# Bf16 products with no reader, new step orders, a split gate broadcast and a halved last normalisation in an attention and mixture-of-experts layer

**Profile.** The page is one execution under the profiler, slowest core; times in us unless marked ns, Lnnn a source line. Parts: engine busy times, 40 slices in busy tenths (PEclk is TensorE's granted clock), DMA queues, the critical chain, the costliest instruction groups (busy, mean ns, idle before and its releaser), DMA issues.

```text
span 383.4 us, 11755 instructions
## 1 busy us (share of the span) xinstructions
PE 326.1 (85%) x4512; PEld 254.3 (66%) x4512; DVE 237.5 (62%) x616; ACT 259.1 (68%) x387; POOL 208.4 (54%) x208
## 2 busy tenths in 40 slices
PE   3485567989999998999899999999999987979991
PEld 1454455767766877787777786777678865865670
DVE  0156528844787388756986589649864894636232
ACT  2826168867887787968886978788878883462231
POOL 5147313756269735875378727872687369441221
PEclk9987569999999999999999999999999998999997
DMA  6701010910175114721191029201731064000001
GB/s 162 265 27 30 13 44 23 213 47 3 56 164 103 46 55 103 147 55 55 53 197 27 27 58 215 58 27 57 170 69 35 2 149 78 19 10 0 0 2 55
DMA packets 21977, 27.99 MB, mean 73 GB/s; under 512 B 2304, under 2 KB 11200, under 8 KB 21952
## 3 DMA queue, kind: packets, MB, share of 16 engines
q1 hardware_dynamic: 21952, 27.63, 30.4%
HBM read 23.47 MB, written 2.33 MB: 67 GB/s over the span
## 4 chain that ended last, share of the span: by engine, by line
PE 61%; DVE 12%; ACT 9%; issue 8%; POOL 4%; DMA 3%; SPq 1%; ACTq 0%; DVEq 0%; POOLq 0%
PE pd L763 11%; PE sc L820 10%; PE pu L713 5%; PE pg L713 4%; PE bank L840 3%; PE pg L715 3%; PE pg L714 3%; PE pu L714 3%; PE pu L715 3%; DVE rt L608 3%; ACT x L538 2%; PE m L803 2%; PE m L863 2%; PE bank L844 2%; PE m L791 2%
## 5 line engine op out<-in xcount | busy, mean ns | idle before, releaser
L423 POOL TENSOR_TENSOR hid<-hid,gate_rows 128x512 f32<-128x512 f32 x60 | 76.4, 1292 | 48.3 <-ACT gate_rows L453 24.8
L632 DVE TENSOR_TENSOR hid<-ga,pu 128x512 f32<-128x512 f32 (+1 forms) x72 | 49.0, 680 | 45.8 <-PE pu L715 40.8
L406 POOL TENSOR_TENSOR sf<-sf,mx 128x512 f32<-128x512 f32 x32 | 36.3, 1133 | 71.0 <-DVE mx L652 70.0
L464 ACT ACTIVATE ga<-pg 128x512 f32<-128x512 f32 (+1 forms) x72 | 43.1, 598 | 38.8 <-PE pg L715 37.7
L763 PEld LDWEIGHTS pd<-wd,hid 128*128 128x128 f32 x512 | 63.5, 191 | 5.7 <-issue 1.7
L820 PE MATMUL sc<-k_groups,q_heads 128*128 128x256 f32 (+1 forms) x256 | 63.6, 394 | 3.8 <-DVE sf L648 3.6
L763 PE MATMUL pd<-wd,hid 128*128 128x128 f32 x512 | 65.2, 276 | 0.0
L413 POOL TENSOR_TENSOR p_prev<-pt,alibi_prev 128x512 f32<-128x512 f32 x32 | 53.0, 1658 | 11.6 <-DVE pt L658 11.6
L820 PEld LDWEIGHTS sc<-k_groups,q_heads 128*128 128x128 f32 x256 | 47.6, 199 | 11.8 <-issue 5.0
L713 PE MATMUL pg<-xh,wg_hi 128*128 128x512 f32 (+1 forms) x72 | 36.6, 508 | 6.1 <-DVE xl L685 3.2
L464 ACT ACT_TABLE_LOAD x29 | 37.2, 1283 | 0.5
(11 more groups left out here) (88 smaller groups left out, 581.3 us busy)
## 6 DMA issues: line engine op xcount, KB each, us to landing
gate_rows<-gates_scratch SPq DMA_DIRECT2D x28, 512.0 KB, 7.9
xtin<-in_xt SPq DMA_DIRECT2D x8, 256.0 KB, 4.5
xtv<-in_xt SPq DMA_DIRECT2D x8, 256.0 KB, 2.7
xin<-in_x SPq DMA_DIRECT2D x8, 256.0 KB, 3.1
out<-ob SPq DMA_DIRECT2D x8, 256.0 KB, 2.3
k_groups<-k SPq DMA_DIRECT2D x28, 64.0 KB, 2.0
hid<-in_w_gate SPq DMA_DIRECT2D x1, 552.0 KB, 5.8
hid<-in_w_up SPq DMA_DIRECT2D x1, 544.0 KB, 6.0
```

The costliest lines, as they stand in the source:

```text
L406: pool.tensor_tensor(flat, flat, mx[:, t % 2, :].rearrange("p (a w) -> p a w", w=1) .broadcast_to([128, G * SBT, W]), ALU.subtract).then_i ...
L423: pool.tensor_tensor(hid[:, j, :], hid[:, j, :], gate_rows[:, j - 1, :], ALU.mult).then_inc(gated, 1)
L464: act.activation(ga[0:rows, j % 3, :], pg[0:rows, :], ACT.Silu).then_inc(silu_out, 1)
L632: dve.tensor_tensor(hid[0:rows, j, :], ga[0:rows, j % 3, :], pu[0:rows, :], ALU.mult).then_inc(hid_done, 1)
```

**Timings so far.**

| | us |
|---|---|
| Time before, median of 3 (range) | 387.02 (386.8 to 387.97) |
| The profiled execution: time / span | 385.38 / 383.4 |
| Busy over the span: PE, PEld, ACT, DVE, POOL | 326.1, 254.3, 259.1, 237.5, 208.4 |
| Fill: start of the span to the end of the first x1 transposes on TensorE | 0 to 52.24 |
| Between: from there to the last sequence's xl on VectorE | 52.24 to 338.36 |
| Drain: from there to the end of the span | 338.36 to 383.4 |

**Reference program.**

```python
x = L0_attn_x                                  # (8, 512, 128), float32
x = _layernorm(x + _L0_attn_ref(x, ...))       # 16 heads of 8, window 32, ALiBi, causal
x = _layernorm(x + _L0_ffn_ref(x, ...))
...
router_logits = jax.nn.sigmoid(x @ gate_w + gate_b)
expert_values, expert_indices = jax.lax.top_k(router_logits, k=2)
expert_values = expert_values / jnp.sum(expert_values, axis=-1, keepdims=True)
hg = jnp.einsum('bsd,edi->bsei', x, experts_wg)
hu = jnp.einsum('bsd,edi->bsei', x, experts_wu)
all_outputs = jnp.einsum('bsei,eid->bsed', jax.nn.silu(hg) * hu, experts_wd)
...
return x + _mlp(x, shared_wg, shared_wu, shared_wd) + expert_weighted
```

**Change tried.** Before the first load has come, TensorE multiplies ones by ones in bf16, eight times, and again four times at each "warm" step of FILL, into the PSUM bank of the down products, which nothing reads then. The input of the first sequence is loaded ahead of the weights of q, k and v. The first sequence's score tiles alternate between two places in PSUM, its k and v are moved by VectorE instead of ScalarE, and ScalarE runs one small exp ahead of its first work. The router's last step makes both gates of all four tiles with two operations on broadcast operands, where it had eight small ones. For the last sequence the gates are laid out twice, cut into a rounded part and the rest, and spread by one fp32r product of 48 rows for each block, where it had a float32 product of 16 rows. The last norm runs in halves on VectorE with one operation of GpSimd for each half, and is stored in halves. The orders in all three tables are new.

```diff
-    PE=[("scores", 0), ("gate_w", 0), ("down", 5), ("up", 0), ("logits_t",), ("scores", 1), ("down", 6),
-        ("gate_w", 1), ("down", 7), ("down", 8), ("gates_t",), ("gate_w", 2), ("up", 1), ("scores", 2),
-        ("gate_w", 3), ("up", 2), ("pv", 0), ("scores", 3), ("gate_w", 4), ("up", 3), ("qk",), ("gate_w", 5),
-        ("pv", 1), ("down", 0), ("down", 1), ("pv", 2), ("up", 4), ("gate_w", 6), ("pv", 3), ("up", 5),
-        ("heads_t",), ("up", 6), ("proj",), ("gate_w", 7), ("down", 2), ("down", 3), ("v",), ("gate_w", 8),
-        ("up", 7), ("down", 4), ("up", 8), ("x1_t",)],
+    PE=[("scores", 0), ("gate_w", 0), ("down", 5), ("logits_t",), ("down", 6), ("scores", 1), ("up", 0),
+        ("gate_w", 1), ("down", 7), ("down", 8), ("gates_t",), ("gate_w", 2), ("scores", 2), ("qk",), ("up", 1),
+        ("pv", 0), ("gate_w", 3), ("scores", 3), ("up", 2), ("down", 0), ("gate_w", 4), ("pv", 1), ("up", 3),
+        ("gate_w", 5), ("pv", 2), ("down", 1), ("up", 4), ("down", 2), ("pv", 3), ("gate_w", 6), ("heads_t",),
+        ("up", 5), ("proj",), ("gate_w", 7), ("up", 6), ("v",), ("gate_w", 8), ("down", 3), ("up", 7), ("down", 4),
+        ("up", 8), ("x1_t",)],
...
 FILL = dict(
-    PE=[("scores", 0), ("scores", 1), ("qk",), ("scores", 2), ("scores", 3), ("pv", 0), ("pv", 1), ("pv", 2),
-        ("pv", 3), ("heads_t",), ("proj",), ("v",), ("x1_t",)],
-    ACT=[("scores", 0), ("weights", 0), ("scores", 1), ("exp", 0), ("scores", 2), ("exp", 1), ("scores", 3),
-        ("exp", 2), ("q", 0), ("q", 1), ("exp", 3), ("k",), ("q", 2), ("weights", 1), ("q", 3), ("heads_t",),
-        ("v", 0), ("x1",), ("v", 1), ("v", 2), ("x1_t",), ("v", 3)],
-    DVE=[("scores", 0), ("scores", 1), ("exp", 0), ("scores", 2), ("exp", 1), ("scores", 3), ("pv", 0), ("exp", 2),
-        ("exp", 3), ("pv", 1), ("proj",), ("weights", 0), ("weights", 1), ("x1_t",)],
-    POOL=[("scores", 0), ("scores", 1), ("exp", 0), ("scores", 2), ("exp", 1), ("scores", 3), ("exp", 2),
-        ("exp", 3), ("xb",), ("proj",)],
+    PE=[("scores", 0), ("scores", 1), ("scores", 2), ("warm", 0), ("scores", 3), ("qk",), ("warm", 1), ("pv", 0),
+        ("pv", 1), ("warm", 2), ("pv", 2), ("warm", 3), ("pv", 3), ("heads_t",), ("warm", 4), ("proj",), ("v",),
+        ("warm", 5), ("warm", 6), ("warm", 7), ("x1_t",)],
+    ACT=[("scores", 0), ("scores", 1), ("exp", 0), ("exp", 1), ("scores", 2), ("scores", 3), ("k",), ("exp", 2),
+        ("q", 1), ("exp", 3), ("q", 2), ("q", 0), ("weights", 0), ("q", 3), ("weights", 1), ("heads_t",), ("v", 0),
+        ("x1",), ("x1_t",), ("v", 1), ("v", 2), ("v", 3)],
+    DVE=[("scores", 0), ("k",), ("scores", 1), ("v", 0), ("exp", 0), ("v", 1), ("exp", 1), ("scores", 2), ("v", 2),
+        ("scores", 3), ("pv", 0), ("exp", 2), ("exp", 3), ("pv", 1), ("weights", 0), ("proj",), ("weights", 1),
+        ("v", 3), ("x1_t",)],
+    POOL=[("scores", 0), ("scores", 1), ("exp", 0), ("exp", 1), ("scores", 2), ("scores", 3), ("exp", 2),
+        ("exp", 3), ("proj",), ("xb",)],
 )
 DRAIN = dict(
-    PE=[("gate_w", 0), ("down", 5), ("logits_t",), ("gate_w", 1), ("down", 6), ("down", 7), ("down", 8), ("up", 0),
-        ("gate_w", 2), ("gate_w", 3), ("gates_t",), ("up", 1), ("spread", 1), ("spread", 2), ("up", 2),
-        ("gate_w", 4), ("down", 0), ("spread", 3), ("gate_w", 5), ("up", 3), ("down", 1), ("spread", 4), ("up", 4),
-        ("gate_w", 6), ("spread", 5), ("up", 5), ("down", 2), ("gate_w", 7), ("up", 6), ("spread", 6),
-        ("gate_w", 8), ("up", 7), ("down", 3), ("down", 4), ("up", 8), ("spread", 7), ("spread", 8)],
+    PE=[("down", 5), ("gate_w", 0), ("down", 6), ("logits_t",), ("up", 0), ("down", 7), ("down", 8), ("gate_w", 1),
+        ("gate_w", 2), ("gates_t",), ("gate_w", 3), ("up", 1), ("down", 0), ("spread", 1), ("spread", 2),
+        ("spread", 3), ("up", 2), ("spread", 4), ("gate_w", 4), ("up", 3), ("spread", 5), ("down", 1), ("up", 4),
+        ("gate_w", 5), ("down", 2), ("spread", 6), ("up", 5), ("gate_w", 6), ("spread", 7), ("up", 6),
+        ("gate_w", 7), ("spread", 8), ("up", 7), ("gate_w", 8), ("down", 3), ("up", 8), ("down", 4)],
...
+        gate_up = pb("gate_up", [128, 2, N])
+        pg, pu = gate_up[:, 0, :], gate_up[:, 1, :]
+        sc_alt = gate_up[:, :, :].rearrange("p a (s g w) -> p (a s) g w", g=G, w=2 * W)
...
+        def scores_psum(b, t):
+
+            return sc_alt if is_first(b) and t % 2 else sc
...
-            for dst, src in ((wqkv[:, :], wqkv_t), (bqkv[:, :], qkv_b), (head_rows[:, :], heads_in)):
-                sp.dma_start(dst, src).then_inc(qkv_in, 16)
...
+            sp.dma_start(wqkv[:, :], wqkv_t).then_inc(w_in, 16)
+            sp.dma_start(bqkv[:, :], qkv_b).then_inc(qkv_in, 16)
+            sp.dma_start(head_rows[:, :], heads_in).then_inc(qkv_in, 16)
...
-            store(B - 1)
-            sp.wait_ge(out_dma, 16 * B)
+            for half in range(2):
+                sp.wait_ge(ob_done, B + half)
+                apart(sp)
+                r = slice(256 * half, 256 * (half + 1))
+                sp.dma_start(out[B - 1, r, :].rearrange("(t p) d -> p t d", p=128),
+                             ob[:, 2 * half:2 * half + 2, :]).then_inc(out_dma, 16)
+            sp.wait_ge(out_dma, 16 * B + 16)
...
+                pool.wait_ge(ffn_in, FFN_IN)
+                pool.tensor_copy(expert_rows[:, :, :], rows_raw[:, :, :]).then_inc(rows_done, 1)
...
+                    elif step[0] == "norm" and isinstance(bo, int) and bo == B - 1:
+                        for half in range(2):
+                            pool.wait_ge(var_done, half + 1)
+                            r = slice(2 * half, 2 * half + 2)
+                            pool.tensor_tensor(rstd2[:, r], rstd2[:, r], minus_half[:, r], ALU.pow).then_inc(rstd2_done, 1)
...
+            act.wait_ge(const_first, 1)
+            act.activation(tiny[:, 1:2], tiny[:, 0:1], ACT.Exp)
...
+                            act.activation(parts[:, :], m1[0:W + E, :], ACT.Copy).then_inc(gt_out, 1)
...
+                    elif kind in ("k", "v") and first_pre:
+                        pass
...
+            dve.memset(ones[:, :], 1.0).then_inc(const_warm, 1)
+            dve.memset(tiny[:, :], 0.0).then_inc(const_first, 1)
...
-                    for n, one in enumerate((first_, second)):
-                        for t in range(T):
-                            last = dve.tensor_scalar(one[:, t, :], places[:, :], spot[:, t, n:n + 1], rg[:, t, n:n + 1],
-                                                     ALU.is_equal, ALU.mult)
-                    link(last)
-                    link(dve.tensor_tensor(gates, first_, second, ALU.add))
+                    wide = lambda a: a.rearrange("p t (n a) -> p (t n) a", a=1).broadcast_to([128, 2 * T, E])
+                    pair = picked[:, :, :, :].rearrange("p t n e -> p (t n) e")
+                    link(dve.tensor_tensor(pair, places[:, :].rearrange("p (a e) -> p a e", a=1)
+                                           .broadcast_to([128, 2 * T, E]), wide(spot[:, :, :]), ALU.is_equal))
+                    link(dve.tensor_tensor(pair, pair, wide(rg[:, :, :]), ALU.mult))
+                    link(dve.tensor_tensor(gates, picked[:, :, 0, :], picked[:, :, 1, :], ALU.add))
+                    if isinstance(b, int) and b == B - 1:
+                        link(dve.tensor_copy(twice[:, :, 0:E], gates))
+                        link(dve.tensor_copy(twice[:, :, W:W + E], gates))
...
+                    if kind in ("k", "v"):
+
+                        if is_first(bp) and kind == "k":
+                            dve.wait_ge(k_mm, 1)
+                            dve.wait_ge(const_pool, 9)
+                            for g in range(G):
+                                r = slice(32 * g, 32 * (g + 1))
+                                last = dve.tensor_scalar(k_groups[r, g, :], m1[r, :], bqkv[r, 1:2], None, ALU.add)
+                            last.then_inc(k_out, 1)
+                        elif is_first(bp):
+                            h = step[1]
+                            dve.wait_ge(v_mm, 1)
+                            dve.tensor_copy(vbd[W * h:W * (h + 1), :, :, h, 0:HD],
+                                            m1[W * h:W * (h + 1), :].rearrange("p (n g d) -> p n g d", n=SB, d=HD)
+                                            ).then_inc(v_out, 1)
+                    elif kind == "weights":
...
+                    elif kind == "gates_t":
+                        if isinstance(bf, int) and bf == B - 1:
+                            dve.wait_ge(gt_out, bf + 1)
+                            dve.tensor_tensor(parts[W:W + E, :], m1[W:W + E, :], parts[W:W + E, :].bitcast(F32),
+                                              ALU.subtract).then_inc(parts_done, 1)
...
+                    elif kind == "residual" and isinstance(bo, int) and bo == B - 1:
+
+                        dve.wait_ge(x1r_done, bo + 1)
+                        dve.wait_ge(ob_done, bo)
```

(104 more changed lines are left out.)

39 lines of the change are left out of this document (20 added, 19 removed).

**Predicted.** It took the fill as bound by a chain of waits, the full turns as near TensorE's limit, the drain as TensorE work. Gains of 10 + 2 + 6 + 1.5 = 19.5 us gave 367.5 us, range 360 to 377.

**Outcome.** The edit saved 6.0% of the run time.

The kernel after takes 365.67 us, the median of 4 executions (363.08 to 368.54); the kernel before takes 387.5 us (386.8 to 390.4). The ratio is 0.9401, with a 95% interval of 0.9313 to 0.949; it leaves out the execution of 368.54 us, which counts as slow. The medians are 21.8 us apart. The profiled executions took 385.38 us before and 367.01 us after, and their spans differ by 383.4 - 365.2 = 18.2 us; what follows accounts for these 18.2.

What follows compares the result with a forecast made beforehand.

Steps and rivals of the forecast that it cites:

- Fill: Before the full turns: a higher clock, overlapping tiles and a shorter chain of waits together save about 10 us.
- A higher clock: In the fill: some six steps like the projection run at half clock, some already faster; 4 us gained.
- The overlap of the score tiles: In the fill: two places for scores, and k and v beside ScalarE, let tiles overlap; 5 us gained.
- Full turns: Six turns near TensorE's limit, with at most 2.25 us idle each: 0.3 us a turn, about 2 in all.
- The failed step: In the full turns: the shorter router reaches only part of TensorE's 2.25 us idle time; 0.3 us a turn taken.
- The forecast loss from more alternations between float32 and fp32r: In the full turns: the new order switches product formats more often; no separate size, within the 0.3 us a turn.
- Drain: After the full turns, a run of TensorE work: 6 us from shorter spread products and 1.5 from the halved norm.
- 6 us for the spread: In the drain: eight products shortened from 1.05 to 0.23 us give 6.6 us, taken as 6 for steps and waits.
- 1.5 for the norm: In the drain: two of GpSimd's three operations dropped, the 1.04 us power run twice, stores by halves; 1.5 us gained.
- the double layout and the subtraction ahead of the first spread: In the drain: these come before the first spread and, with other waits, lower the gain from 6.6 to 6 us.
- The other side: In six full turns TensorE waits 4 us longer for VectorE or GpSimd: 24 us, about 391.5; slower given chance 0.04.

**Why the prediction was right in its sum and wrong in its steps.**

**The sum.** The forecast was 367.5 us, in a range of 360 to 377, and the kernel takes 365.67. That it came so close is luck: two errors in the full turns cancelled. From the third full turn on they gained 10.9 us, where about 2 were forecast for all of them, and the first two lost 8.3 us, for which nothing in the forecast allowed.

**What made the kernel faster.** Mainly two things: TensorE hardly waits any more in the later full turns, and the products that spread the last sequence's gates are shorter. Of the 18.2 us between the two profiled spans, 7.4 come from the drain and 10.9 from the third full turn onwards (203.2 us before and 192.3 after, from the third start of xl to the last; xl is the step of VectorE that a sequence needs last before its experts). The fill's 8.2 us are lost again in the two turns behind it, 89.7 us after in place of 81.5. In the later turns the new order has the larger part: with the old order of the full turns put back alone that stretch took 197.8 us, with the router's eight small operations put back alone 194.8. By the whole kernel's time the largest single cause that the runs show is the fp32r form of the gates' spread: with the float32 products put back alone, in the drain's new order, the kernel took 377.3 us, 11.6 us more, and its drain 49.8 us (45.7 before, 38.4 after). That is more than the change won there, because TensorE's clock was at half level for part of that drain and at 1.00 in the same part of the kernel before; between before and after the products themselves make 5.3 us.

**Fill, 10 us forecast, 8.2 measured.** The parts were mis-sized. A higher clock was to give 4 us; with every product that nobody reads replaced by two instructions that do nothing the fill was only 1.5 us longer, though the clock then was 0.50 from 30 to 40 us. Two reasons are in the trace after: unread products themselves stand in the chain for 1.49 and 0.81 us, and the first scores wait until 12.2 us for a transfer of constants, so that a faster start of q and k buys nothing there. The overlap of the score tiles was to give 5 us. On TensorE the first tile starts 2.2 us earlier than before and the fourth 7.8 us earlier (20.17 us in place of 27.96), so 5.6 us are won between them; but the products of q and k for the next sequence moved out from between them too, and no run parts the two. With the score tiles in one place again the executions took 365.8 to 379.4 us, and only one of 377.96 us left a trace, so what the two places gave is not shown.

**Full turns, 0.3 us a turn forecast, 1.8 measured.** TensorE's idle time of 2.25 us a turn was rightly read as the limit of the gain. The failed step is the guess that the shorter router and the new order would reach only a little of it: 0.42 us are left. Of the waits before, 0.8 us in a steady turn were for the router, and the rest stood in the attention's products and before the experts', for VectorE's xl and hid. With the old order put back alone, beside the short router, a steady turn took 39.8 us in place of 38.6: the router's wait stayed away, and waits in those other places came back, 1.5 us together. With the router's eight small operations put back alone it took 39.0 us. The forecast loss from more alternations between float32 and fp32r did not come: TensorE's busy time in a turn is 38.17 us before and 38.18 after.

**The term that was not there, +8.3 us.** In the first full turn TensorE stands still for 5.12 us in the middle of a step without a semaphore wait, while a burst of transfers comes in, the spread gates of the first sequence (four of 512 KB) among them, and one packet of instructions in its midst. Behind it the clock falls to a mean of 0.75 for 6 us. With the transfers of the gates cut to an eighth alone, the first turn took 39.8 us in place of 47.5, its clock stayed at 1.00, and the kernel took 360.2 us, 5.5 less. With the old order put back alone the burst was as large, the first turn took 39.1 us, and the longest such wait was 0.4 us; the packet came at 65.1 us there, in the middle of the burst, and at 71.1 us in the kernel after. So a burst alone does not make the stop, and why the packet came earlier there is not shown. Nor does every stop need a burst: with the gates' transfers cut, one of 2.0 us was left in the first turn while the kernel moved no data. The first turns are also why the old order made the kernel no slower (364.8 us): what it loses from the third turn on it wins in the first two, 5.5 against 10.1 us in its trace, which is of the shortest of four executions.

The Trainium skill, "Runtime: NRT & Kernel Launch", section "Instruction fetch mechanics", says that the program is streamed in blocks of 16 KiB through the engine's own DMA queue, and calls the cost of a boundary "mostly hidden". The size agrees with the packet of 0.02 MB in this trace; hidden the cost is not here, with 5.12 us. The packet's record starts at 71.1 us and TensorE goes on at 73.87, 2.8 us later. The other runs repeat this distance: 70.1 and 72.88 us with the small router operations, 70.4 and 73.11 with the float32 spread, 307.8 and 310.54 without the unread products, 76.7 and 79.32 in the stop without a burst. So TensorE's stops follow these packets, and not the end of the data transfers; what the 2.8 us are made of was not found. The full turns 2 to 6 are one loop in the program; from 131 to 292 us, while it runs the second time and on, the queue moves nothing and TensorE has no such stop. The second turn's mean clock of 0.96 comes from about 3 us at 0.50 from 121.3 us on, right behind a wait of 1.0 us for GpSimd and a stop of 1.0 us; that these made it fall was not tested.

**Drain, 6 us for the spread and 1.5 for the norm forecast, 5.5 and 1.9 measured.** Both terms held. TensorE's work ends 31.7 us behind the last xl in place of 37.2, and the end of the span follows 6.7 us later in place of 8.5. The eight spread products fell from 8.07 to 2.81 us in the chain, which is 5.3 of the 5.5; 0.82 us for each was too much, as five of the eight took 0.42 to 0.43 us and not 0.23. The forecast took 0.6 us off for the double layout and the subtraction ahead of the first spread and for other waits. The first spread does start 12.2 us behind the last xl in place of 11.4, but with the float32 products put back, without layout and subtraction, it started 12.2 us behind it too: the 0.8 us belong to the new order.

**The other side.** The forecast named a turn order that makes TensorE wait as the strongest way to a slower kernel. Something of the kind did come, for the first turns alone, and by all that the traces show through the loading of the program, not through another engine.

**What to carry to other kernels.**

Cut both traces at the same steps of the work before a gain is added up: here the fill's gain was gone two turns later, and the totals alone would have credited it. A wait for "issue" in the middle of a run of instructions without semaphores is a hint at program loading: look for a packet on the instruction queue shortly before the wait ends; if a large transfer is under way, change it alone, and see if the wait goes. An order of steps is worth judging by its steady turn and by its first turns apart: here the kernel after had no such stop in the loop's later turns, and in the first, the second and the last turn the stops changed from edit to edit.

**What the runs showed of the hardware.**

TensorE stopped for 5.12 us in the middle of a step while a burst of transfers took 94.7% of the DMA engines, and went on 2.8 us after the start of a packet of instructions. Eleven stops of 1.6 to 4.9 us in the other traces ended 2.6 to 2.9 us after the start of such a packet too. The place moves with the program: with unread products replaced by instructions that do nothing, one such wait of 3.9 us appeared in the last full turn, where the kernel after has none of that length.

A busy TensorE is no guard for its clock: with three float32 products of 16 rows one behind the other, the granted clock fell to 0.50 while TensorE was busy 6.00 us of 6.00, and the fp32r products then took 0.43 us each in place of 0.23. The waits ahead of the spreads were not the difference: the kernel after has the same three (1.6 us together, 1.7 in this run), and its clock stayed at 1.00. In the kernel before, where the same products stand one or two at a time between others, the clock was 1.00 from 345 to 375 us. What in these products lets it fall was not tested.

In the first 10 us the granted clock in the rows reads 1.00 also in the kernel before, while its first product of q takes 2.04 us there and the same product 0.86 us in a later turn; by these lengths the clock was at its half level there, earlier than that column shows it.
